# Five GpSimd levels in place of four in four of the seventeen 4-bit code tiles, and the orders rewritten

**Profile.** How to read it: one execution, slowest core, us unless ns; L and a number is a source line. 1 busy time by engine, 2 the same in 40 slices (tenths; PEclk the granted TensorE clock), 3 DMA queues, 4 the chain that set the end, 5 groups by cost and what they waited for, 6 DMA issues and landing times. The chain is left out here.

```text
span 414.7 us, 5387 instructions; the slowest of 8 cores (409.9 to 414.7 us)
## 1 busy us (share of the span) xinstructions
PE 311.8 (75%) x1696; PEld 233.0 (56%) x1696; DVE 351.6 (85%) x473; ACT 298.0 (72%) x531; POOL 312.5 (75%) x248
## 2 busy tenths in 40 slices
PE   0769769799879897494637649499788696979966
PEld 0354559768637563362337518497555373459955
DVE  2396998879789888998899897999999989899883
ACT  0632488998999997957317874698889688977940
POOL 0954469969996999988454967889797989859960
PEclk9988979999889989889566987979999999879989
DMA  7957644688970957361110212712656404100000
GB/s 190 255 164 253 189 167 157 212 295 247 340 283 3 209 195 229 116 240 51 51 51 2 57 45 73 282 48 91 219 194 247 136 17 176 62 2 2 0 0 27
DMA packets 16796, 57.82 MB, mean 139 GB/s; under 512 B 4992, under 2 KB 6528, under 8 KB 12416
## 3 DMA queue, kind: packets, MB, share of 16 engines
q1 hardware_dynamic: 14320, 48.89, 35.8%
q10 hardware_dynamic: 2448, 8.59, 6.6%
HBM read 57.21 MB, written 0.26 MB: 139 GB/s over the span
## 5 line engine op out<-in xcount | busy, mean ns | idle before, releaser
L1217 DVE SCALAR_TENSOR_TENSOR ps<-sign,ps 128x1024 f32<-128x1024 bf16 (+1 forms) x170 | 201.9, 1188 | 17.5 <-ACT ps L941 5.0
L924 ACT ACTIVATE sign<-v,shift 128x1024 bf16<-128x1024 f32 (+1 forms) x170 | 183.6, 1124 | 6.1 <-DVE ps L1217 3.6
L547 POOL TENSOR_TENSOR pooled<-pooled,slope 128x1024 f32<-128x1024 f32 (+1 forms) x51 | 116.1, 2277 | 3.4
L533 POOL TENSOR_SCALAR slope<-v 128x1024 f32<-128x1024 f32 (+1 forms) x68 | 69.0, 1014 | 6.4 <-POOL pooled L547 1.9
L564 PE MATMUL ps<-xnT,q_ring 128*128 128x128 f32 x512 | 67.8, 297 | 1.4 <-ACT xnT L817 1.4
L564 PEld LDWEIGHTS ps<-xnT,q_ring 128*128 128x128 f32 x512 | 66.5, 214 | 2.2 <-ACT xnT L817 2.2
L564 PE MATMUL ps<-o_ring,oT 128*128 128x512 f32 x128 | 59.5, 609 | 1.0 <-ACT oT L868 0.8
L504 POOL TENSOR_TENSOR v<-v,inv 128x1024 f32<-128x1024 f32 (+1 forms) x17 | 31.3, 1839 | 35.5 <-DVE inv L1202 35.4
L542 POOL TENSOR_SCALAR slope<-slope 128x1024 f32<-128x1024 f32 (+1 forms) x51 | 51.4, 1009 | 2.9
L564 PEld LDWEIGHTS ps<-o_ring,oT 128*128 128x128 f32 x128 | 23.6, 195 | 26.1 <-issue 24.1
L564 PE MATMUL ps<-ctxT,kv_ring 128*128 128x128 f32 x128 | 19.3, 298 | 9.2 <-DVE krot L1082 5.3
(11 more groups left out here) (178 smaller groups left out, 499.5 us busy)
## 6 DMA issues: line engine op xcount, KB each, us to landing
o_ring<-in_o SPq DMA_DIRECT2D x16, 1024.0 KB, 6.6
q_ring<-in_q SPq DMA_DIRECT2D x16, 1024.0 KB, 6.9
kv_ring<-in_kv SPq DMA_DIRECT2D x16, 512.0 KB, 6.1
v<-in_gates ACTq DMA_DIRECT2D x11, 512.0 KB, 5.2
v<-in_downs ACTq DMA_DIRECT2D x4, 512.0 KB, 3.7
region<-in_w SPq DMA_DIRECT2D x1, 1024.0 KB, 11.9
region<-in_wb SPq DMA_DIRECT2D x1, 1024.0 KB, 6.6
v<-in_downs ACTq DMA_DIRECT2D x2, 352.0 KB, 4.5
```

What stands on the lines that cost most here:

```text
L533: pool.tensor_scalar(tile_slope(n, j % 2), v_n, factor * STEEP, -at * STEEP, ALU.mult, ALU.add).then_inc(s_pool_step, 1)
L547: pool.tensor_tensor(sum_n, sum_n, tile_slope(n, j % 2), ALU.add).then_inc(s_pooled if j == levels - 1 else s_pool_step, 1)
L924: act.activation(tile_sign(n, k), tile_v(n), ACT.Sign, bias=shift[:, SIGNED[k + 1]:SIGNED[k + 1] + 1], scale=shifts[SIGNED[k + 1]][0]).the ...
L1217: dve.scalar_tensor_tensor(tile_sum(n), tile_sign(n, k), half_rise(SIGNED[k + 1]), tile_sum(n), ALU.mult, ALU.add).then_inc(s_step, 1)
```

**Starting point.**

| | value |
|---|---|
| median of 3 runs | 416.35 us |
| the profiled execution: its own time | 416.52 us |
| its span on the slowest core (cores: 409.9 to 414.7) | 414.7 us |
| DVE busy | 351.6 us (85%), 473 instructions |
| POOL busy | 312.5 us (75%), 248 instructions |
| PE busy | 311.8 us (75%), 1696 instructions |
| ACT busy | 298.0 us (72%), 531 instructions |
| DVE in the chain that ended last | 19% of the span on the page |

**Reference program.**

```python
flat = w.reshape(-1, 64)
absmax = jnp.max(jnp.abs(flat), axis=1, keepdims=True)
normalized = flat / jnp.where(absmax == 0, 1.0, absmax)
bounds = (NF4_CODE[:-1] + NF4_CODE[1:]) * 0.5      # 15 bounds
idx = jnp.searchsorted(bounds, normalized)
w_q = (NF4_CODE[idx] * absmax).reshape(shape)       # for w1, w2 (1376 x 512) and w3 (512 x 1376)
...
y = (silu(x @ w1_q.T) * (x @ w2_q.T)) @ w3_q.T
```

**Modification.** In tiles 8, 9, 15 and 16 GpSimd takes five levels (1, 4, 7, 10, 13) in place of four (1, 5, 9, 13), and ScalarE and VectorE one sign fewer each (9 in place of 10 beside the first). In the other 13 tiles the split stays as it was. Counters that assumed one number of signs in each tile now go by a table, and the sequence strings of all five engines are new.

```diff
-POOLED = (1, 5, 9, 13)
-SIGNED = tuple(k for k in range(N_LEVELS) if k not in POOLED)
-N_SIGNS = len(SIGNED) - 1
+MORE_POOLED = (8, 9, 15, 16)
+def pooled_levels(n):
+    return (1, 4, 7, 10, 13) if n in MORE_POOLED else (1, 5, 9, 13)
+def signed_levels(n):
+    return tuple(k for k in range(N_LEVELS) if k not in pooled_levels(n))
+FIRST_SIGN = [sum(len(signed_levels(m)) - 1 for m in range(n)) for n in range(len(CODE_TILES) + 1)]
...
 SYNC_ORDER, TENSOR_ORDER, SCALAR_ORDER, VECTOR_ORDER: new strings
...
 GPSIMD_ORDER (its end)
-    "... s5 c1 n1 s6 c1 s4 k1 s2 n1 c1 s6 c1 s2 n1 s5 c1 s7 k1 n1 c1 s11 n1 s1 c1 s12 n1 s12 "
+    "... s4 n1 s1 c1 s4 c1 s7 c1 s3 n1 c1 s7 c1 s3 n1 s7 c1 s1 n1 k1 s4 c1 s5 n1 s10 c1 s8 n1 s16 "
...
 GpSimd, rises()
-                levels = len(POOLED)
-                steps = len(names) - 1
+                    pooled_n = pooled_levels(n)
+                    levels = len(pooled_n)
...
-                        return steps * n + names.index(name) + 1
+                        return first + names.index(name) + 1
...
 ScalarE, signs()
-                    for k in range(N_SIGNS):
+                    for k, level in enumerate(signed_levels(n)[1:]):
...
 VectorE, codes()
-                    for k in range(N_SIGNS):
+                    for k, level in enumerate(signed_levels(n)[1:]):
                         yield
-                        dve.wait_ge(s_sign, N_SIGNS * n + k + 1)
+                        dve.wait_ge(s_sign, FIRST_SIGN[n] + k + 1)
...
-                        dve.scalar_tensor_tensor(tile_sum(n), tile_sign(n, k), half_rise(SIGNED[k + 1]), tile_sum(n), ALU.mult, ALU.add).then_inc(s_step, 1)
+                        dve.scalar_tensor_tensor(tile_sum(n), tile_sign(n, k), half_rise(level), tile_sum(n), ALU.mult, ALU.add).then_inc(s_step, 1)
```

More of the change, by code:

```diff
@@ L151, with least @@
 TURNS = [(c, ("gate", m, c)) for c in range(N_CODE12) for m in (0, 1)] + [(N_CODE12 + len(W3_PARTS) * t + part, ("down", t, e, c, n)) for t in (0, 1) for e, c, n, part in W3_CHUNKS]
-POOLED = (1, 5, 9, 13)
-SIGNED = tuple(k for k in range(N_LEVELS) if k not in POOLED)
-N_SIGNS = len(SIGNED) - 1
+MORE_POOLED = (8, 9, 15, 16)
[3 more added lines that the diff above has]
+    return tuple(k for k in range(N_LEVELS) if k not in pooled_levels(n))
 STEEP = 2.0 ** 60
-UNIT = 0.5 * NF4_RISES[SIGNED[0]]
+UNIT = 0.5 * NF4_RISES[0]
+FIRST_SIGN = [sum(len(signed_levels(m)) - 1 for m in range(n)) for n in range(len(CODE_TILES) + 1)]
 def half_rise(k):
     return 0.5 * NF4_RISES[k] / UNIT
-LEAST = NF4_CODE[0] / UNIT + sum(half_rise(k) for k in SIGNED)
+def least(n):
+    return NF4_CODE[0] / UNIT + sum(half_rise(k) for k in signed_levels(n))
 C_LOADS = 28
@@ L188 @@
 SYNC_ORDER = (
-    "i12 k5 o2 i1 o1 k1 q3 k1 q1 k1 q1 l2 q1 l2 k1 l2 o1 i2 l1 k1 q1 i2 l1 k1 i1 l1 q1 l1 o1 l1 q1 l1 o2 l6 q1 l3 o1 l4 o1 k1 l4 k1 q1 o1 k4 q1 o1 q2 o1 q2 "
-    "o1 q1 o4 "
+    "i11 k2 i1 k2 o2 i1 k2 i1 k1 i1 q3 k1 q1 k1 l2 q1 i2 o1 l2 q1 l2 k1 l1 q1 l1 i1 q1 o2 q1 l12 o1 l2 q1 l2 o1 l1 k1 o1 l3 o1 k1 l1 q1 o1 k5 q2 o1 q2 o1 q1 "
+    "o2 q1 o3 "
 )
 TENSOR_ORDER = (
-    "c3 k3 w2 c1 w1 c2 k2 c2 k1 c2 t1 c2 k1 c3 t1 k1 c6 t1 c1 k1 c1 t1 c6 t1 c2 t1 c2 t1 c4 t1 c5 t1 k1 c3 t1 c4 k1 t1 k1 t1 c3 t1 c1 k1 c3 t1 c1 k1 c2 t1 "
-    "c1 k1 c1 t1 c3 t2 k1 c4 t1 c1 t1 k1 c20 t1 c10 t1 c3 t1 c1 t4 c1 t1 c1 t1 c1 t1 c1 t2 c2 t2 c1 "
+    "c3 k3 c1 k1 w2 c1 w1 c1 k1 c1 k1 c1 k1 t1 c2 k1 c2 t1 c3 t1 k1 c1 t1 c4 t1 c9 t1 c4 t1 c3 t1 c5 t1 c1 k1 t1 c3 k1 c3 t1 c2 t1 k1 c3 k1 c2 k1 c1 t1 c1 "
+    "t2 c2 t1 c1 k1 c1 t1 c1 k1 c2 t1 c2 t1 k1 c4 t1 c19 t1 c6 t1 c1 t1 c1 t1 c3 t1 c2 t1 c1 t3 c1 t1 c2 t1 c1 t1 c1 t2 c2 "
 )
 SCALAR_ORDER = (
[5 rows of a table removed]
[5 rows of a table added]
 )
 VECTOR_ORDER = (
[4 rows of a table removed]
[3 rows of a table added]
 )
 GPSIMD_ORDER = (
-    "n2 c1 s11 n1 s1 c2 s3 c2 s8 n1 s3 c1 s3 n1 s11 n1 s11 n1 s11 n1 s9 k2 s4 n1 s5 c2 s2 k1 s2 k1 s4 n1 s1 c3 k1 s4 c1 n1 s7 k1 s4 c1 s2 n1 s3 c1 k1 s6 c1 "
-    "s5 c1 n1 s6 c1 s4 k1 s2 n1 c1 s6 c1 s2 n1 s5 c1 s7 k1 n1 c1 s11 n1 s1 c1 s12 n1 s12 "
+    "c1 n2 s6 n1 s12 c2 s3 c2 n1 s7 c1 s5 n1 s6 n1 s14 n1 s13 n1 s10 k2 s1 n1 s8 c1 k1 s3 n1 s3 c1 k1 s6 c2 s1 c1 s3 c1 n1 s1 k1 s9 k1 s6 c1 n1 k1 s3 k1 c1 "
+    "s4 n1 s1 c1 s4 c1 s7 c1 s3 n1 c1 s7 c1 s3 n1 s7 c1 s1 n1 k1 s4 c1 s5 n1 s10 c1 s8 n1 s16 "
 )
@@ L360, in tile_sign @@
             _, a, b = CODE_TILES[n]
-            return sign[:, (N_SIGNS * n + k) % SIGN_RING, 0:b - a]
+            return sign[:, (FIRST_SIGN[n] + k) % SIGN_RING, 0:b - a]
         def tile_sum(n):
@@ L375, in steps_made @@
         def steps_made(n, k):
-            return N_SIGNS * n + k + 1
+            return FIRST_SIGN[n] + k + 1
         def blocks(t):
@@ L506, in rises @@
             def rises():
-                levels = len(POOLED)
[L510 to L513, removed]
-                steps = len(names) - 1
+                first = 0
                 yield
@@ L517, in rises @@
                     v_n, sum_n = tile_v(n), pooled_part(n)
+                    pooled_n = pooled_levels(n)
+                    levels = len(pooled_n)
+                    names = ["slope 0", "slope 1", "clip 0", "clip 1"]
+                    for j in range(2, levels):
+                        names += [f"slope {j}", f"add {j - 1}", f"clip {j}"]
+                    names.append(f"add {levels - 1}")
                     def made(name):
-                        return steps * n + names.index(name) + 1
+                        return first + names.index(name) + 1
                     def slope_of(j):
-                        factor, at = shifts[POOLED[j]]
+                        factor, at = shifts[pooled_n[j]]
                         yield
@@ L535, in clip @@
                     def clip(j):
-                        rise, low = NF4_RISES[POOLED[j]] / UNIT, 0.0 if j else LEAST
+                        rise, low = NF4_RISES[pooled_n[j]] / UNIT, 0.0 if j else least(n)
                         yield
@@ L557, in rises @@
                     yield from add(levels - 1)
+                    first += len(names) - 1
             in_turn(GPSIMD_ORDER, c=in_order(norms(), chain(), rotations()), k=rotated_keys(), n=scaled(), s=rises())
@@ L919, in signs @@
                             act.wait_ge(s_scaled, n + 1)
[L920 to L924, removed]
+                        if FIRST_SIGN[n] + k >= SIGN_RING:
+                            act.wait_ge(s_step, FIRST_SIGN[n] + k - SIGN_RING + 1)
+                        act.activation(tile_sign(n, k), tile_v(n), ACT.Sign, bias=shift[:, level:level + 1], scale=shifts[level][0]).then_inc(s_sign, 1)
                     if n + V_RING < len(CODE_TILES):
-                        act.wait_ge(s_sign, N_SIGNS * (n + 1))
+                        act.wait_ge(s_sign, FIRST_SIGN[n + 1])
                         act.wait_ge(s_first, n + 1)
@@ L939, in first_signs @@
                     act.wait_ge(s_scaled, n + 1)
-                    k = SIGNED[0]
-                    act.activation(tile_sum(n), tile_v(n), ACT.Sign, bias=shift[:, k:k + 1], scale=shifts[k][0]).then_inc(s_first, 1)
+                    act.activation(tile_sum(n), tile_v(n), ACT.Sign, bias=shift[:, 0:1], scale=shifts[0][0]).then_inc(s_first, 1)
             def turned():
@@ L1216, in codes @@
                             dve.wait_ge(s_first, n + 1)
-                        dve.scalar_tensor_tensor(tile_sum(n), tile_sign(n, k), half_rise(SIGNED[k + 1]), tile_sum(n), ALU.mult, ALU.add).then_inc(s_step, 1)
+                        dve.scalar_tensor_tensor(tile_sum(n), tile_sign(n, k), half_rise(level), tile_sum(n), ALU.mult, ALU.add).then_inc(s_step, 1)
                     yield
                     dve.wait_ge(s_pooled, n + 1)
-                    dve.wait_ge(s_step, steps_made(n, N_SIGNS - 1))
+                    dve.wait_ge(s_step, FIRST_SIGN[n + 1])
                     dve.tensor_tensor(tile_sum(n), tile_sum(n), pooled_part(n), ALU.add).then_inc(s_added_pool, 1)
```

**Forecast.** VectorE was taken to bound the kernel where the change acts. Signs 4.9 us less 0.4 us for GpSimd gave 4.5 us; less some 1.3 us for waits, about 3.2 us faster: 413.1 us, between 409.8 and 417.0.

**Effect.** Change in run time: +1.8%.

The changed kernel took 424.36 us (median; 423.08 to 425.5 us) beside 416.81 us for the kernel before. The ratio is 1.0175, with an interval of 1.0131 to 1.0218: it is slower by 1.75%, where 0.8% faster was forecast.

A forecast was written before the change was run, and what follows sets the result against it.

The forecast's parts named there:

- signs dropped on VectorE: Tiles 8, 9, 15 and 16: three wide tiles and one narrow give back 4.9 us, 2.3 of it in the tail.
- 0.4 us for a late GpSimd: Tail: room of 9.6 us against 7.7 us of new work plus 2.3 us by which VectorE comes earlier.
- some 1.3 us: All engines' new orders: taken off the gain for places where they run an engine into a wait.
- VectorE as the bound where the change acts: Busy for 85% of the span, next to no gap between signs in the last two tiles; each dropped sign shortens its row.
- Tiles 8 and 9 beside GpSimd's idle time: Between the attentions: 8.9 us of new GpSimd work falls beside its 8.78 us wait for block maxima; most should cost nothing.
- GpSimd in the tail: Last two tiles: 4.2 us slack plus 5.37 us idle before the last norm take the new work; late by about 0.4 us.
- The path that the prediction named for a slower kernel: Tail: the 5.37 us idle stays unfilled, GpSimd ends at 408.6, time about 418.5 us; slower by over 0.3% given 0.20.

**Why the prediction missed.**

The prediction had two parts: signs dropped on VectorE bring 4.9 us, less 0.4 us for a late GpSimd, and "some 1.3 us" were taken off for waits in the rewritten orders. It said 413.1 us; 424.36 us was measured. The step that failed above all is this last one, the 1.3 us for the orders. The rewritten orders alone, with the old split of levels, took 425.08 us against 416.61 us for the kernel before: 8.5 us, or 2.2%, in place of 1.3 us. That is the main cause of the outcome. (The time is that of the slowest core. Averaged over the cores, the rewritten orders lengthened the span by 5.5 us, the whole change by 6 to 7 us.)

**Part of it is VectorE held up by GpSimd.** The new orders put small VectorE instructions that read and write SBUF inside GpSimd's long additions. A clamp (it keeps the block maxima of a code tile off zero) of 128 x 16 values takes 0.17 us alone and took up to 2.32 us, to the end of the 2.35 us addition beside it. The 17 clamps took 11.7 us in place of 5.1 us. With the clamp left out of both kernels the distance shrank from 1.75% to 1.00%, so the held clamps are about 3 us of the 7.5 (with the intervals of the runs, some 0.4 to 6 us). The prediction counted GpSimd's work only as something that VectorE waits for at the pooled part; it did not see that GpSimd makes VectorE's own instructions longer. This matches the Trainium skill, "SBUF — State Buffer", section "Who interferes with whom": a `tensor_scalar` on SBUF can run in a mode that takes the port pair shared with GpSimd, and whoever issues first keeps it for the whole instruction. By that rule the reduction next to the clamp never contends. The trace agrees with both: the clamps end within 0.05 us of GpSimd's instruction, and the reduction kept its mean (1,176 ns before, 1,178 ns after).

**The other part stays in the orders.** Without the clamp the new orders alone still cost 1.25%, about 5 us. How they do it stays open: what the traces show was not tested apart. The chain of layers comes late, since more code turns stand ahead of it: the third norm 8 us, the last norm 8.9 us later (4.4 us without the clamp). Yet VectorE can't use what it did ahead: without the clamp it has 22 code instructions left behind the last norm in place of 30 (two of the eight are dropped signs), and it is idle there for 9.0 us in place of 3.4 us until the codes are done, waiting for GpSimd and ScalarE. And behind the last tile's codes TensorE has 22 products left in place of 14:

```profile
408.79 3.29 PE L564 MATMUL ps<-region,o_ring 128*128 128x256 f32 x14 [0.76 <-ACT region L957]
```

```profile
412.30 5.95 PE L576 MATMUL ps<-region,o_ring 128*128 128x256 f32 x22
```

The first row is the kernel before, the second the changed one: 2.7 us more at the very end. Some 0.8 us of it is that each product took longer (270 against 235 ns, in stretches with a granted clock of 0.81 against 1.00); the eight products more are about 1.9 us.

**The opening is the smaller part.** The first 60 us looked guilty, as the third norm comes 8 us late there. With the old opening put back in the changed kernel that norm was on time and the kernel still took 422.39 us, 1.51% over before; the lateness came back in the first attention (fourth norm at 179.5 us, against 172.9 before). So the opening accounts for 1 to 2 us of the 7.5, by the intervals about 3 us at most.

**The signs' 4.9 us did not arrive.** VectorE's sign additions did shrink by 4.7 us (201.9 to 197.2 us). The step from there to time was wrong as well, for the prediction took VectorE as the bound where the change acts, from its busy share of 85% and the small gaps between signs. In the new orders, five levels in the four tiles against four everywhere is worth 0.4% with the clamp by the ratios (424.4 against 425.1 us) and 0.25% without it (417.2 against 418.4 us), neither clear of the noise. With the clamp left out, four levels in the last two tiles in place of five took 416.7 us against 417.2 us: VectorE had two signs more to add and waited less for GpSimd, and no difference can be measured. So dropping signs in the tail brought nothing there; which engine sets the end is not shown by it.

**Tiles 8 and 9 beside GpSimd's idle time.** The prediction let GpSimd's extra 8.9 us fall into its 8.78 us wait for block maxima. By itself that was wrong: with the split alone and the old orders VectorE waited 18.3 us for the pooled parts of the four tiles and the kernel took 430.9 us. That idle time stood in GpSimd's sequence ahead of most of tile 8's levels, and they could not move into it without new orders. With the new orders VectorE waited for no pooled part of tiles 8 and 9, though GpSimd's wait shrank only to 6.12 us: the work found its room elsewhere. That this term cost nothing came true, but not for the reason given.

**GpSimd in the tail** was in part as forecast: the idle time ahead of the last norm was filled (5.37 to 0.97 us), and VectorE waited 2.7 us in all for the pooled parts of the last two tiles, where 0.4 us had been worked out from a last norm that was not late. The path that the prediction named for a slower kernel, that idle time left unfilled and 418.5 us, was not the one taken.

**Not TensorE's clock.** The granted clock was 0.82 to 0.85 of full speed over the cores in the changed kernel's profile and 0.89 to 0.90 before, as a mix of stretches at 1.2 and 2.4 GHz, and PE was busy for 11.6 us more. In all four executions of the changed kernel the mean over the cores was 0.83. But 19 executions of the kernel before on one chip had means of 0.81 to 0.85 and took 417.3 us in the median, and seven on another chip, with 0.85 to 0.88, took 416.6 us. At the lower clock the kernel before is thus still 7 us faster. And the new orders with the old split ran in one execution at a mean of 0.891 and took 426.8 us.

**What to carry to other kernels.**

When work goes from one engine to another, look for engines that make each other's instructions longer, not only for waits: compare min, median and max of each small instruction in the two traces. A busy time that rises while the instruction count falls is the sign of it, as held time is counted as busy. And where engines run in a fixed sequence, cost the sequence as a change of its own: here it was 8.5 us, while the work that was moved made no difference clear of the noise. A piece of a sequence has no price of its own either: the opening that cost the changed kernel 1 to 2 us cost 7 us in front of the old orders.

**What the runs showed of the hardware.**

A VectorE `tensor_scalar` on 128 x 16 float32 values in SBUF took 174 ns free and up to 2.34 us when it began inside a GpSimd instruction, ending 0.03 to 0.04 us behind it. `reciprocal` on the same 16 values took 0.25 us in every tile of both kernels (0.23 us on 11 values), although 104 of the 272 began inside a GpSimd instruction, and the additions of signs into PSUM kept their mean of 1,188 ns, so these were not held.
